# A graph layer with four edge buffers instead of three, and the preparation's scratch laid into the first one-hot buffer

## The diff under test

`TURN` goes from 3 to 4: four edge buffers and four destination buffers, four loads before the first wait, and each later load waits for a block one earlier than before. The actions tied to `TURN` (the store of h, the two first `load_gathered`) stay behind `load(TURN)`, `load(TURN + 2)` and `load(TURN + 9)`, whose numbers grow by one. `STORE_LAG` goes from 7 to 8. Nine tiles that only the preparation uses are laid into `hot[0]`, which is first written as a one-hot by `first_hots`, after their last use.

The edge buffer that is added takes 13,824 bytes of each partition. The instructions and their sizes stay as they were.

```diff
--- before.py
+++ after.py
@@ -22,7 +22,7 @@
 GROUPS = P // GROUP
 GT = 9
 SPLIT = 100
-TURN = 3
+TURN = 4
 OBS = 4
 WINS = 3
 WINDOW = P // STEP
@@ -41,7 +41,7 @@
 ROWS_FROM = 4
 ROWS_EVERY = 13
 ROWS_PER = 3
-STORE_LAG = 7
+STORE_LAG = 8
 KEYS_AFTER = 24
 DEVIATION_AT = (15, 24)
 RES_FIRST = 36
@@ -131,20 +131,33 @@
         steps = lo_home[0:DP + 1, :, :, :].rearrange("p k t n -> p (k t n)").bitcast(I32)[:, 0:DW]
         S_lo = scratch[1][:, DW:2 * DW]
         early = hot[1][:, :, :].rearrange("p t w -> p (t w)")
+        first = hot[0][:, :, :].rearrange("p t w -> p (t w)")
+        cuts = [0]
+
+        def borrowed(rows, words):
+            cuts.append(cuts[-1] + words)
+            return first[0:rows, cuts[-2]:cuts[-1]]
+
+        stat = borrowed(P, 3 * NT).rearrange("p (a t) -> p a t", a=3)
+        s_v = borrowed(DP + 1, 3 * DK).bitcast(I32).rearrange("p (a k) -> p a k", a=3)
+        s_key = borrowed(DP + 1, 2 * DK).bitcast(F16).rearrange("p (a k two) -> p a k two", a=2, two=2)
+        group_ids = borrowed(SPLIT, SPLITS * STEP).bitcast(I32).rearrange("p (q e) -> p q e", e=STEP)
+        group_less = borrowed(SPLIT, SPLITS * STEP).rearrange("p (q e) -> p q e", e=STEP)
+        iota_i = borrowed(P, P).bitcast(I32)
+        z_marks_i = borrowed(P, ZW).bitcast(I32)
+        diff_i = borrowed(P, P).bitcast(I32)
+        assert cuts[-1] <= GROUPS * GT * GROUP
         bn = early[:, 0:6 * NT].rearrange("p (t s) -> p t s", s=6)
         picked = early[:, 6 * NT:6 * NT + 2 * GCOLS].rearrange("p (a q k) -> p a q k", a=2, k=2 * GROUPS)
         CONSTS_AT = 6 * NT + 2 * GCOLS
         below = early[:, CONSTS_AT:CONSTS_AT + P]
         upto = early[:, CONSTS_AT + P:CONSTS_AT + 2 * P]
         total = early[0:PAIRS, CONSTS_AT + 2 * P:CONSTS_AT + 3 * P]
-        stat = sb("stat", [P, 3, NT])
         rstd = sb("rstd", [P, NT])
         shift = sb("shift", [P, NT])
         slo = lo_home[0:DP + 1, :, :, :].rearrange("p k t n -> p (k t n)")[:, 0:DK * P].rearrange("p (k n) -> p k n", n=P)
         SH = PAIRS + 1
         shi = z_home[0:DP + 1, :, :, :].rearrange("p k t n -> p (k t n)")[:, 0:DK * SH].rearrange("p (k n) -> p k n", n=SH)
-        s_v = sb("s_v", [DP + 1, 3, DK], I32)
-        s_key = sb("s_key", [DP + 1, 2, DK, 2], F16)
         falls = sb("falls", [DP + 1, 1])
         hist = sb("hist", [P, PAIRS])
         cnt = sb("cnt", [P, 2, PAIRS])
@@ -163,8 +176,6 @@
         group_row_i = sb("group_row_i", [SPLIT, SPLITS], I32)
         group_node_i = sb("group_node_i", [SPLIT, SPLITS], I32)
         group_node = sb("group_node", [SPLIT, SPLITS])
-        group_ids = sb("group_ids", [SPLIT, SPLITS, STEP], I32)
-        group_less = sb("group_less", [SPLIT, SPLITS, STEP])
         group_count = sb("group_count", [SPLIT, SPLITS])
         group_start = sb("group_start", [SPLIT, SPLITS])
         span = sb("span", [1, GCOLS])
@@ -178,12 +189,9 @@
         place_i = sb("place_i", [P, GT], I32)
         place = sb("place", [P, GT])
 
-        iota_i = sb("iota_i", [P, P], I32)
         iota_w = sb("iota_w", [P, GROUP])
         iota_z = sb("iota_z", [P, P], F16)
-        z_marks_i = sb("z_marks_i", [P, ZW], I32)
         z_marks = sb("z_marks", [P, ZW], F16)
-        diff_i = sb("diff_i", [P, P], I32)
         ident = sb("ident", [P, P])
         ident16 = sb("ident16", [P, P], F16)
         ones = sb("ones", [P, P])
@@ -398,9 +406,8 @@
                 sp.dma_start(out[b * P:b * P + rows, :], gather_ob[0:rows, :]).then_inc(gather_stored, 16)
 
             sp.wait_ge(tab_ready, 1)
-            load(0)
-            load(1)
-            load(2)
+            for b in range(TURN):
+                load(b)
             sp.wait_ge(tab_ready, SPLITS)
             for b in range(TURN, NM):
                 sp.wait_ge(edges_done, b - TURN + 1)
```

## What the kernel has to compute

```python
h = jnp.maximum(_layernorm(x, axis=-1), 0.0)
m = h[src] + edge_attr_96
aggr = jax.ops.segment_sum(m, dst, num_segments=6250)
hidden = jax.nn.relu(aggr @ W1 + b1)          # 96 -> 192
mlp_out = hidden @ W2 + b2                    # 192 -> 96
return x + (1.0 + eps[0]) * h + mlp_out
```

## Where the time went without the edit

| | us |
|---|---|
| median of 3 executions | 524.78 (523.12 to 526.3) |
| the profiled execution | 525.66, span 523.8 |
| PE busy | 471.7 (90%) |
| DVE busy | 483.0 (92%) |
| ACT busy | 414.5 (79%) |
| POOL busy | 298.1 (57%) |

### Its profile

The page is one execution under the profiler, slowest core; times in us unless marked ns, Lnnn a source line. Parts: engine busy times, 40 slices in busy tenths (PEclk is TensorE's granted clock), DMA queues, the critical chain, the costliest instruction groups (busy, mean ns, idle before and its releaser), DMA issues.

```text
span 523.8 us, 22553 instructions
## 1 busy us (share of the span) xinstructions
PE 471.7 (90%) x9174; PEld 449.8 (86%) x9174; DVE 483.0 (92%) x727; ACT 414.5 (79%) x637; POOL 298.1 (57%) x188
## 2 busy tenths in 40 slices
PE   0426999599999999999999999999999999999995
PEld 0315999499999899999999999999999999999994
DVE  8999999599999899999999998899999899999970
ACT  1798888488888777888888788888888888887871
POOL 1420000788888888688888888888888881000000
PEclk9997899899999999999999999999999999999998
DMA  8678987999889997999988799998888896775000
GB/s 239 221 217 261 273 226 203 257 240 219 229 223 239 279 220 194 256 255 266 224 217 222 179 206 273 250 266 211 232 199 190 212 239 163 205 210 150 6 10 21
DMA packets 96901, 110.03 MB, mean 210 GB/s; under 512 B 68934, under 2 KB 70586, under 8 KB 96664
## 3 DMA queue, kind: packets, MB, share of 16 engines
q1 hardware_dynamic: 74888, 98.39, 63.9%
q0 software_dynamic: 21904, 10.13, 15.5%
HBM read 102.00 MB, written 6.48 MB: 207 GB/s over the span
## 4 chain that ended last, share of the span: by engine, by line
PE 79%; DVE 9%; ACT 5%; issue 4%; DMA 1%; SPq 1%; DVEq 0%; ACTq 0%
PE agg_ps L1089 31%; PE oct_ps L1077 22%; PE agg_ps L1083 14%; PE key_ps L1101 5%; PE mlp_ps L1106 4%; DVE lo_hot L599 2%; ACT adj L921 2%; ACT gathered_edges L957 2%; DVE hot L606 2%; DVE z L599 1%; PE key_ps L1094 1%; DMA dst<-in_dst 1%; DMA gathered_edges<-in_dst 1%; ACT hid L934 1%; DVE agg L796 0%
## 5 line engine op out<-in xcount | busy, mean ns | idle before, releaser
L921 ACT ACTIVATE adj<-oct_ps 128x784 f16<-128x784 f32 x360 | 299.8, 865 | 74.6 <-PE oct_ps L1077 69.9
L528 POOL DMA_INDIRECT gathered_edges<-h_rows,gather_src x144 | 262.3, 1822 | 48.7 <-issue 41.2
L1089 PE MATMUL agg_ps<-hl,adj 128*128 128x192 f16 x2205 | 233.8, 246 | 0.2 <-ACT adj L921 0.2
L599 DVE TENSOR_TENSOR lo_hot<-iota_z,key 128x2048 f16<-128x2048 f16 x180 | 218.9, 1216 | 0.0
L1077 PE MATMUL oct_ps<-z,lo_hot 128*128 128x98 f16 x2880 | 191.7, 209 | 12.3 <-DVE lo_hot L599 6.6
L1077 PEld LDWEIGHTS oct_ps<-z,lo_hot 128*128 128x128 f16 x2880 | 165.6, 99 | 14.9 <-issue 8.2
L1089 PEld LDWEIGHTS agg_ps<-hl,adj 128*128 128x128 f16 x2205 | 174.1, 98 | 2.8 <-ACT adj L921 0.5
L599 DVE TENSOR_TENSOR z<-z_marks,key 128x1568 f16<-128x1568 f16 x180 | 174.0, 966 | 0.0
L1083 PE MATMUL agg_ps<-edges,hot 128*32 128x96 f32 x3240 | 78.5, 252 | 2.3 <-DVE hot L752 2.3
L1083 PEld LDWEIGHTS agg_ps<-edges,hot 128*32 128x32 f32 x3240 | 69.1, 112 | 7.8 <-DVE hot L752 2.6
L490 POOL DMA_INDIRECT win<-packed_keys,row_i x23 | 27.7, 1206 | 70.7 <-DMA gathered_edges<-in_edge_attr 63.4
(11 more groups left out here) (145 smaller groups left out, 193.5 us busy)
## 6 DMA issues: line engine op xcount, KB each, us to landing
edges<-in_edge_attr SPq DMA_DIRECT2D x180, 432.0 KB
gathered_edges<-in_edge_attr SPq DMA_DIRECT2D x16, 432.0 KB
dst<-in_dst SPq DMA_DIRECT2D x180, 4.5 KB
gathered_edges<-h_rows,gather_src POOLq DMA_INDIRECT x144
out<-ob SPq DMA_DIRECT2D x45, 48.0 KB
packed_keys<-adj SPq DMA_DIRECT2D x1, 1632.0 KB, 5.9
h_rows<-gathered_edges SPq DMA_DIRECT2D x1, 1200.0 KB, 13.2
h_rows<-gathered_edges SPq DMA_DIRECT2D x1, 1152.0 KB, 8.9
```

Of the source, the lines that this page charges most:

```text
L528: nc.gpsimd.indirect_dma_start(out=gathered[k][:, g, t, :], out_offset=None, in_=h_dram, in_offset=bass.IndirectOffsetOnAxis(ap=gather_src ...
L599: return nc.vector.tensor_tensor(out.rearrange("p t (w two) -> p t w two", two=2), marks[0:out.shape[0], 0:width].rearrange("p (o w two) - ...
L921: return nc.scalar.activation(adj[k][:, :, 2 * OCT * o:2 * OCT * (o + 1)].rearrange("p h (t q) -> p t h q", q=2), oct_ps[:, o % 2, :].rear ...
L1089: last = nc.tensor.matmul(agg_ps[buf][:, 0:2 * C], adj[buf][:, h, :], hl[:, h, :], start=False, stop=(h == NT - 1), skip_group_check=True)
```

## On the chip

| kernel | median us | executions |
|---|---|---|
| before | 524.99 | 4, 523.12 to 526.3 |
| changed | 519.44 | 4, 518.8 to 529.02 |

What follows compares the result with a forecast made beforehand. TensorE and VectorE alternate as the limit, both nearly full; another edge buffer can give back VectorE's destination waits. 5.7 - 2 + 2.5 = 6.2 us gained, so 518.5 us, range 514.5 to 523.

Steps and rivals of the forecast that it cites:

- the wait of 5.70 us: VectorE's wait near 94 us for block 6's destinations, TensorE 6.0 us behind it; claimed to go whole, 5.7 us gained.
- new waits: VectorE's waits for window 4 in block 6, and load 7 issued only after the gathered load; 2 us given back.
- the order: SyncE's queue: load 6 ahead of the gathered load, its destinations there by 92.5 us, before VectorE asks at 93.9.
- later waits: VectorE's three shorter destination waits, 4.5 us together; load 13 leaves the second gathered load's shadow, some 2.5 us gained.
- the fetch of window 4: GpSimd's fetch after the gathered edges land, at 93.63 us before; claimed to move to near 101 us.
- the other side: Late window 4 costs VectorE all its gain, late GpSimd gathers make block 14 wait: about 528 us; slower 0.06.
- the stores and the scratch: Store lag and scratch in the one-hot buffer: claimed to cost nothing, stores keeping their distance, buffer overwritten after its last reader.

## Looking back

### Why the prediction was right, and where it was lucky

The main cause of the gain in the first measurement (524.99 to 519.44 us): the wait of 5.70 us in which VectorE stood at 94 us for the destinations of block 6, and TensorE behind it for 6.0 us, is gone. The load of that block now stands ahead of the gathered load in SyncE's queue (the edge values of a block that is summed with gathered rows), and the destinations were used at 93.56 us instead of 99.62. The prediction named this wait and this reason. With 5.7 us for it, 2 us back for new waits and 2.5 us from later ones it came to a gain of 6.2 us.

Taken for the whole gain, the order is too narrow a reason. With the new order and three buffers the kernel took 528.0 us against 524.63, for the wait only moved: 4.48 us behind window 4 (a block of source keys that GpSimd fetches and VectorE needs) one block later, and, with that window fetched early, 2.85 us behind the destinations of block 7 (527.46 against 524.77 us). With four buffers and the old order it took 521.05 us against 524.63, and 520.61 against 524.77 with window 4 early; both ratios, 0.9939 and 0.9942, have intervals below 1. But the fourth buffer does not take this wait away by itself. In the five profiles with the old order the wait goes with the moment at which SyncE reaches the gathered load, be it with three buffers (5.70 us at 81.67, 4.89 at 79.84, 3.46 at 78.94) or with four (3.35 us at 79.57, 0.81 at 77.55). So the order removes this wait, as the prediction says; the buffer gains by itself, through the later waits; and the new order pays only with the buffer, and reliably only when the windows are early too: with window 4 early the changed kernel took 518.88 us, 1.7 us less than the old order beside it, though the intervals of the two ratios overlap. As it was made, the change moved the gathered load behind one more load, and in 24 further executions that cost on the median what the rest had gained.

The later waits for destinations, 4.5 us together, had been put down to the order too, and half of them, some 2.5 us, were to reach the end. The reason was wrong: they are gone with four buffers in the old order as well, and with the new order and three buffers waits of 1.95, 1.74 and 2.43 us stay. It is the buffer that takes them away. The size was too large. VectorE's join of block sums, which comes once a block, ran 5.7 us earlier than before at 105 us, 8.0 us earlier at 185 us, 8.9 us at 329 us and 6.7 us at the last block (509.00 against 515.67). So VectorE gained some 4 us from the later waits, and about 1 us of it was left at the end. The rest went into longer waits for TensorE, which from 160 to 460 us was busy 98.8 to 99.5% of the time; before the change, and after it (us in total, times, longest):

```profile
DVE agg L796 <- PE agg_ps L1089: 12.9, 18, 2.0
```

```profile
DVE agg L803 <- PE agg_ps L1096: 16.0, 21, 2.1
```

The new waits were taken as a fixed 2 us, and they are nothing of the kind. GpSimd fetches windows 4 and later only when the first gathered load has landed, which the prediction saw. It put the fetch of window 4 near 101 us; it came at 96.33 us in the execution of 518.8 us, where VectorE waited 0.3 us for it, and at 98.60 and 99.20 us in two long ones. In the one of 526.12 us VectorE waited 7.0 us (4.5 for window 4, 2.4 for window 5); in the one of 527.4 us it waited 5.3 us for three windows, and TensorE 2.9 us for the gathers of block 14 (rows of h that GpSimd adds to the gathered load). That is the case that the prediction had put on the other side, at about 528 us, with a chance of 0.06 for a slower kernel, and it occurs in a large part of the executions: of 24 further ones, with medians of 524.27 and 525.35 us beside 524.77 and 523.83 us of the kernel before, ten took 526 us or more, and seven 528 us or more, which none of the 65 executions of the kernel before beside them did.

So the forecast of 518.5 us met the first median of four executions by luck, in two ways. Three of those four were short ones, of 520.64 us or less, against six of the next 24. And in the short case two errors cancelled, 1.5 us too much for the later waits and 1.7 us too much for the new one.

That the late windows are the main cause of the spread is shown by moving their fetch. With windows 4, 5 and 6 fetched before the wait for the gathered load the changed kernel took 518.7 us and at most 522.34 in 12 executions, where the changed kernel on the same chip took 525.35 us and reached 529.64; the same early fetch in the kernel before gave 523.31 against 523.83 us, no measurable gain. What sets the moment at which SyncE reaches the gathered load (84.14, 86.18 and 86.55 us in three profiles of the same kernel) is not settled; the traces show single issues of up to 1.52 and 1.97 us in place of 0.33 in the later two, and why they are slow was not tried.

That the stores and the scratch cost nothing was right. The scratch in the one-hot buffer alone (eight tiles by the diff, not nine) took 524.09 us against 524.63, a ratio of 0.9989 (0.9957 to 1.0021). With the output stores seven blocks behind the loads instead of eight the changed kernel took 522.97 us with a 1.89 us window wait in its profile, and with the windows early it took 518.62 us, against 518.7 with eight.

GpSimd's part agrees with the Trainium skill, page "DMA: Bandwidth & Descriptors", section "Anatomy of one DMA": a semaphore wait is served on the issuing sequencer before the DMA is dispatched. In the trace window 4's fetch stood 66.33 us behind a wait for a load that it did not need, in a queue that works in order; fetched ahead of that wait, it was issued at 37.17 us.

### What to carry to other kernels

A change of depth moves everything whose place in the queue is counted from the number of buffers, so list what now lands later and who asks for it; here it was a small fetch placed behind a wait for the big load. Measure the depth with the old order first: four buffers with the old order gave 521.05 and 520.61 us, in 24 executions at most 524.54 us, while the change as it was made gave short executions near 519 us and long ones up to 530.87 us. Then move the small fetch ahead of the wait: with that the changed kernel took 518.7 us, in 12 executions at most 522.34 us. When slack is of the size of the jitter in a queue, a few executions tell little, and the profiles of a short and of a long execution tell the cause.

### What the runs showed of the hardware

The issue of one 432 KB load on SyncE takes 0.33 us as a rule and at times much more, up to 2.27 us in these profiles, at the same place of the same program in some executions only: the second 432 KB issue of load 5 of the changed kernel took 0.79 us in one profile and 1.97 us in another. The eight such issues of loads 4 and 5 took 6.46 us in the kernel before and 3.25 us with four buffers and the old order, and that made most of the difference between 81.67 and 77.55 us at which SyncE reached the gathered load.

The issue of the second half of the store of h, 1.2 MB, took 4.5 to 5.6 us in all fourteen profiles, and the 4.5 KB load issued next took 3.2 to 4.8 us, in place of 0.33.

A window fetch of 128 KB that ended its issue at 97.86 us (96.33 + 1.53) was read at 102.07 us by VectorE, which waited for it: 4.2 us later. By the fit on the page "DMA: Bandwidth & Descriptors" of the Trainium skill, section "Anatomy of one DMA", an estimate would be 2.3 us; in this stretch, where the DMA engines were busy 90% of the time, the measured time is 1.8 times that.

TensorE's granted clock from 26 to 60 us was 0.85 in some profiles and 1.00 in others of the same or nearly the same program. In the kernel before it was 0.50 from 50 to 55 us, the lower level of 1.2 GHz, and with the scratch alone it stayed at 1.00, 2.4 GHz, though TensorE had been busy 2.6 and 2.4 of the 5 us from 40 us on and 2.8 and 3.0 of the next 5 us. The first join of block sums came at 63.67 us with 0.85 (before) and at 63.51 us with 1.00 (the scratch alone), so the dip cost next to nothing while VectorE was the limit, busy 33.4 of the 34 us in both.
